# First transfers of a recurrent-plus-attention kernel: own semaphores, two queues, the recurrent bias as one row

**Profiler page.** How to read it: one execution, slowest core, us unless ns; L and a number is a source line. 1 busy time by engine, 2 the same in 40 slices (tenths; PEclk the granted TensorE clock), 3 DMA queues, 4 the chain that set the end, 5 groups by cost and what they waited for, 6 DMA issues and landing times.

```text
span 483.0 us, 11357 instructions
## 1 busy us (share of the span) xinstructions
PE 298.4 (62%) x4161; PEld 208.4 (43%) x4161; DVE 337.8 (70%) x1140; ACT 252.9 (52%) x568; POOL 140.0 (29%) x132
## 2 busy tenths in 40 slices
PE   4389799875043656645999988631006877888400
PEld 3155455453022344534667756621003655666400
DVE  0025758989989877775356645799988876677884
ACT  1123233220042876776899966747054556656734
POOL 2000354446423666544000000422001136462400
PEclk9577767565755987775799989986557899999855
DMA  4533720000000011101122343300000000000033
GB/s 110 130 89 85 168 62 5 3 1 1 0 0 24 25 26 37 36 24 38 32 72 75 84 113 81 94 2 1 0 1 0 2 0 1 1 1 1 1 87 88
DMA packets 35120, 19.34 MB, mean 40 GB/s; under 512 B 3488, under 2 KB 34240, under 8 KB 35072
## 3 DMA queue, kind: packets, MB, share of 16 engines
q1 hardware_dynamic: 35072, 18.71, 15.1%
HBM read 12.04 MB, written 6.65 MB: 39 GB/s over the span
## 4 chain that ended last, share of the span: by engine, by line
DVE 27%; issue 24%; PE 22%; POOL 9%; ACT 6%; SPq 5%; DMA 5%; POOLq 0%; DVEq 0%; ACTq 0%
PE ps L1744 7%; PE ps L1754 3%; PE ps L1731 2%; PE ps L1569 2%; PE ps L1674 2%; DMA Vb<-v_scratch 2%; ACT X L892 2%; DMA x_st<-in_x_dram 1%; POOL UP L674 1%; DVE R L1330 1%; DVE HS L1180 1%; PE ps L1659 1%; POOL QK L736 1%; POOL QK L741 1%; POOL QK L734 1%
## 5 line engine op out<-in xcount | busy, mean ns | idle before, releaser
L776 ACT ACTIVATE hsT<-ps 128x32 f32<-128x32 f32 x128 | 25.2, 197 | 77.6 <-PE ps L1569 77.6
L857 ACT ACTIVATE Pb<-ps 128x1024 f32<-128x1024 f32 x64 | 61.9, 1022 | 7.0 <-PE ps L1731 6.7
L1659 PE MATMUL ps<-ident,UP 128*128 128x128 f32 x64 | 13.4, 348 | 67.8 <-issue 35.9
L1569 PE MATMUL ps<-hsT,wh_sb 128*32 128x32 f32 x1016 | 40.3, 232 | 6.2 <-ACT hsT L776 3.5
L1682 PE MATMUL ps<-wqkv_sb,uT 128*128 128x384 f32 x64 | 30.1, 607 | 22.4 <-ACT uT L799 22.4
L1659 PEld LDWEIGHTS ps<-ident,UP 128*128 128x128 f32 x64 | 8.9, 174 | 74.0 <-issue 44.8
L726 POOL TENSOR_TENSOR QK<-QK,ada 128x512 f32<-128x512 f32 x8 | 11.8, 1478 | 99.7 <-DVE QK L1315 99.6
L1569 PEld LDWEIGHTS ps<-hsT,wh_sb 128*32 128x32 f32 x1016 | 24.6, 127 | 36.3 <-ACT hsT L776 35.3
L1744 PE MATMUL ps<-Pb,Vb 128*32 128x128 f32 x1024 | 37.2, 289 | 3.7 <-DMA Vb<-v_scratch 3.2
L1209 DVE COPY x_st<-ps 128x512 f32<-128x512 f32 x32 | 22.1, 691 | 24.7 <-PE ps L1744 24.7
L1812 PEld LDWEIGHTS ps<-w_sb,Pb 128*128 128x128 f32 x256 | 31.3, 192 | 6.7 <-issue 6.7
(11 more groups left out here) (260 smaller groups left out, 800.5 us busy)
## 6 DMA issues: line engine op xcount, KB each, us to landing
v_scratch<-Vaug SPq DMA_DIRECT2D x16, 144.0 KB, 2.5
Vb<-v_scratch SPq DMA_DIRECT2D x32, 72.0 KB, 2.1
x_st<-in_x_dram SPq DMA_DIRECT2D x32, 64.0 KB, 2.7
X<-in_x_dram SPq DMA_DIRECT2D x16, 128.0 KB, 3.6
o_scratch<-ob SPq DMA_DIRECT2D x32, 64.0 KB, 2.0
out_dram<-X SPq DMA_DIRECT2D x16, 128.0 KB, 2.5
ada<-ada_scratch SPq DMA_DIRECT2D x4, 384.0 KB, 5.7
U<-o_scratch SPq DMA_DIRECT2D x8, 128.0 KB, 2.8
```

Of the source, the lines that this page charges most:

```text
L776: A.activation(hsT[par][:, s * N:(s + 1) * N], ps[:, par, s * N:(s + 1) * N], ACT.Tanh).then_inc(h_ready, 1)
L857: A.activation(Pb[par][:, 2 * hf:2 * hf + 2, :, :].rearrange("p g j q -> p (g j q)"), ps[:, bank:bank + 2, :].rearrange("p g c -> p (g c)" ...
L1569: ins = mm(ps[c:c + 32, par, s * N:(s + 1) * N], wh_sb[:, c:c + 32], rhs, start=False, stop=s == STEPS - 1, skip_group_check=True)
L1659: ins = turn(ps[:, bank, k * P:(k + 1) * P], UP[par][:, k, 0:D], ident[:, :])
```

**Old kernel.**

| what | before |
|---|---|
| median of 3 runs | 484.74 us |
| the profiled execution: its own time, its span | 485.04 us, 483.0 us |
| busy in the span: PE, VectorE, ScalarE, GpSimd | 298.4, 337.8, 252.9, 140.0 us |
| chain that ended last, by engine | DVE 27%, issue 24%, PE 22%, POOL 9% |
| a transfer of `x` into `x_st`, issue to landing | 2.7 us (median of 32) |
| granted TensorE clock 0 to 17, 17 to 25, 25 to 40 us | 0.92, 0.50, 0.79 of full speed |

**Computes.**

```python
xW = jnp.einsum('ntd,dh->nth', x, Wx) + b
def step(prev_h, xw_t):
    next_h = jnp.tanh(prev_h @ Wh + xw_t)
    return (next_h, next_h)
_, hs = jax.lax.scan(step, h0, jnp.swapaxes(xW, 0, 1))     # h0 = cond
x = x + jnp.swapaxes(hs, 0, 1)
ada = t_emb @ w_ada + b_ada                                # t_emb = cond
sh_msa, sc_msa, g_msa, sh_mlp, sc_mlp, g_mlp = jnp.split(ada, 6, axis=-1)
xn = layer_norm(logmap0(x))
xm = expmap0(xn * (1 + sc_msa) + sh_msa)
...   # q, k, v, attention, output, residual
...   # the same with w_f1, w_f2, residual
```

**Modification.**

`rnn_w` is split into `cond_in`, `wx_in`, `wh_in` and `b_in`; `w_ada` and `b_ada` get `ada_w`. The four operands of the recurrence are issued by ScalarE's queue in place of SyncE's. The bias `b` is no longer repeated over 128 partitions: GpSimd clears the tile and one row is loaded (the other matmul operand holds a row of ones at partition 0 and zeros elsewhere, so only that row counts). GpSimd makes the identity first and the larger constants later; an unused tile goes. TensorE turns the condition ahead of `x`. The wait for all other weights moves to the first turn of `w1` in the last group, and to ScalarE behind its recurrence.

```diff
+            act.dma_start(cond_sb[:, :], cond).then_inc(cond_in, 16)
+            act.dma_start(wx_sb[:, :], Wx).then_inc(wx_in, 16)
+            act.wait_ge(b_cleared, 1)
+            act.dma_start(b_rows[0:1, :], b.unsqueeze(0)).then_inc(b_in, 16)
+            act.dma_start(wh_sb[:, :], Wh).then_inc(wh_in, 16)
...
             load_steps(0, 0)
-            sp.dma_start(wx_sb[:, :], Wx).then_inc(rnn_w, 16)
-            sp.dma_start(cond_sb[:, :], cond).then_inc(rnn_w, 16)
-            sp.dma_start(wh_sb[:, :], Wh).then_inc(rnn_w, 16)
-            sp.dma_start(b_rows[:, :], b.unsqueeze(0).broadcast_to([P, D])).then_inc(rnn_w, 16)
             load_steps(1, 1)
-            sp.dma_start(wada_sb[:, :], w_ada).then_inc(all_w, 16)
-            sp.dma_start(bada[:, :], b_ada.unsqueeze(0).broadcast_to([N, 6 * D])).then_inc(all_w, 16)
+            sp.dma_start(wada_sb[:, :], w_ada).then_inc(ada_w, 16)
+            sp.dma_start(bada[:, :], b_ada.unsqueeze(0).broadcast_to([N, 6 * D])).then_inc(ada_w, 16)
...
-            pe.wait_ge(pool_const, 5)
-            pe.wait_ge(pool_chain, 3)
+            pe.wait_ge(pool_chain, 2)
+            pe.wait_ge(cond_in, 16)
+            turn(ps[:, 2, 0:N], cond_sb[:, :], ident[0:N, 0:N]).then_inc(condT_ps, 1)
             x_transposes(0, 0, 1)
-            pe.wait_ge(rnn_w, 64)
-            turn(ps[:, 2, 0:N], cond_sb[:, :], ident[0:N, 0:N]).then_inc(condT_ps, 1)
+            pe.wait_ge(pool_first, 2)
+            pe.wait_ge(b_in, 16)
             for k in range(TILES):
                 bias(0, k)
+            pe.wait_ge(wx_in, 16)
             for k in range(TILES):
                 x_product(0, 0, k)
+            pe.wait_ge(wh_in, 16)
...
             def ada_piece(n):
                 if n == 0:
-                    pe.wait_ge(all_w, (12 + ROWG + CHUNKS) * 16)
+                    pe.wait_ge(ada_w, 32)
                     pe.wait_ge(h_ready, 1)
...
             def w1_transpose(c):
+                if c == 0:
+                    pe.wait_ge(all_w, (10 + ROWG + CHUNKS) * 16)
```

More of the change, by code:

```diff
@@ L170, in build @@
         carry = sb("carry", [P, 2])
-        ones = sb("ones", [P, 1])
         U0 = [sb(f"U0{i}", [P, TILES, D]) for i in range(2)]
@@ L232, in build @@
         ps = ctx.enter_context(nc.psum_tensor("ps", [P, 8, 512], F32))
-        rnn_w = sem("rnn_w")
+        cond_in, wx_in, wh_in, b_in, ada_w = (sem(n) for n in ("cond_in", "wx_in", "wh_in", "b_in", "ada_w"))
         all_w = sem("all_w")
@@ L242, in build @@
         pool_first = sem("pool_first")
+        b_cleared = sem("b_cleared")
         pool_chain = sem("pool_chain")
@@ L612, in _ @@
             G.memset(ident[:, :], 0.0).then_inc(pool_chain, 1)
+            G.memset(b_rows[:, :], 0.0).then_inc(b_cleared, 1)
+            pool.wait_ge(pool_chain, 1)
+            G.affine_select(out=ident[:, :], in_=ident[:, :], compare_op=ALU.not_equal, fill=1.0, base=0,
+                            pattern=[[-1, P]], channel_multiplier=1).then_inc(pool_chain, 1)
             G.memset(first_row[:, :], 0.0).then_inc(pool_first, 1)
             pool.wait_ge(pool_first, 1)
-            G.memset(first_row[0:1, :], 1.0).then_inc(pool_const, 1)
+            G.memset(first_row[0:1, :], 1.0).then_inc(pool_first, 1)
+            pool.wait_ge(pool_chain, 2)
+            G.tensor_copy(ident16[:, :], ident[:, :]).then_inc(pool_const, 1)
             G.memset(Vaug[:, :, :, :], 1.0).then_inc(pool_const, 1)
-            G.memset(ones[:, :], 1.0).then_inc(pool_chain, 1)
             for i in range(2):
@@ L621, in _ @@
                 G.memset(Vb[i][:, :], 0.0).then_inc(pool_const, 1)
[L622 to L626, removed]
             pool.wait_ge(ada_in, 16 * TILES)
@@ L778, in _ @@
             by_pairs(act, group)
+            act.wait_ge(all_w, (10 + ROWG + CHUNKS) * 16)
             act.wait_ge(w1T_ps, 1)
@@ L1040, in add_ada @@
                 all_rows = {0: 5, 1: 6}
-                dve.wait_ge(all_w, (12 + ROWG + CHUNKS) * 16)
+                dve.wait_ge(ada_w, 32)
                 for half, bank in all_rows.items():
@@ L1651, in _ @@
             w1_products()
+            pe.wait_ge(pool_const, 4)
             def u_transposes(j, par, bank, ready, copied, copies, done):
```

**Predicted.** The serial recurrence, TensorE and ScalarE taking turns, sets the order in the first 40 us. Gains of 7.7 and 2.2 us (9.9), cut to 7.2 by the wait for group 2's x, take 484.74 to 477.5 us, range 474.8 to 481.0.

**Effect.** The kernel now needs 1.6% less time.

The changed kernel takes 476.4 us (median of 4 runs, 475.6 to 477.45) against 484.35 us of the kernel before, run beside it (median of 4, 482.97 to 485.15). The ratio is 0.984 with a 95% interval of 0.9808 to 0.9872: faster by 1.6%, or 7.95 us by the medians. The profiled execution took 475.96 us, its span is 473.9 us (483.0 before).

What follows compares the result with a forecast made beforehand.

Steps and rivals of the forecast that it cites:

- The wait of 7.7 us goes: TensorE's first product with the condition weights no longer waits 7.7 us for the last of all weights, which it doesn't use.
- The start comes 2.2 us earlier: At the start, TensorE's bias matmuls follow the turns of x directly, no longer behind the repeated bias row: 2.2 us earlier.
- A new wait takes part of it back: TensorE's first turn of group 2's x, due at 22.1 us, waits for its landing at about 24.8: shift 7.2, not 9.9.
- Four issues less bring x forward by their 1.9 us: Four issues of about 0.47 us leave SyncE's queue, so group 2's x issue ends at about 22.1 us, not 23.94.
- No fixed event later absorbs the shift: From 75 us VectorE, 18.32 of 20 us full, starts its chain earlier by the same amount; nothing fixed later absorbs it.
- A lower clock for the recurrence could cost 9 us: TensorE's eight matmuls per step take 0.34 us, not 0.27: 9 us over 128 steps, about 487 us; slower by over 0.5%: 0.04.

**Why the prediction was right.**

The main cause of the 7.95 us is the wait of the first condition product for weights that it doesn't use. With that one wait put back into the changed kernel, the time was 480.82 us against 476.4, by the ratios to the kernel before 0.9935 against 0.984, and the first turn of the x of group 2 fell back from 24.86 to 30.32 us. Freed alone in the kernel before, it moved that turn from 31.98 to 26.95 us and gave 479.35 us.

- **The wait of 7.7 us goes.** It did: the product started at 15.28 us with no wait ahead of it. `w_ada` and `b_ada` stood near the front of the queue and had landed by 8.5 us.
- **The start comes 2.2 us earlier, as the bias matmuls follow the turns of x directly.** They did follow directly, but the gain was over-sized: the first recurrent step moved from 10.95 to 9.25 us, 1.70. The x of group 0 was turned at 4.79 us, not 4.42, and the `x Wx` products behind the bias took a little longer than before.
- **A new wait takes part of it back: the x of group 2, issued behind all other weights, lands at about 24.8 us, which makes a shift of 7.2 and not of 9.9.** This was the step that made the forecast good. The first turn of that x stood at 24.86 us, a shift of 7.12. The first trace of the changed kernel hides the reason: it shows only 0.28 us of wait on x, behind a hold of 2.13 us that no semaphore explains. But a second run of the same kernel had no such hold, waited 2.48 us for x, and had the turn at 24.91 us. The landing of x sets the place, and the hold only fills the same gap. With the start held back by 1.03 us the turn was not later (24.36 us) and the time was 475.88 against 475.98 us. That the landing was met to 0.1 us is in part luck: the forecast added a median landing of 2.7 us to an end of the issues at 22.1. The issues ended at 21.71 us in one profile and at 22.71 in the other, and the last piece landed 3.11 and 2.16 us behind, at 24.82 and 24.87 us.
- **Four issues less bring x forward by their 1.9 us.** Right in size: the transfer behind the first two loads of x, `w_ada`, is issued at 4.50 us in place of 6.39, and the last piece of the x of group 2 lands, by the trace's own records, at 24.82 us (24.87 in the second profile) in place of 26.77. Four small transfers put back into the queue took 1.20 us of it, and the first turn came 0.89 us later. The freed wait alone gives a first turn at 26.95 us and the whole change 24.86; of these 2.09 us, 0.89 are shown to be queue length. What makes the rest (the remainder of the queue, the bytes of the repeated bias row, the second queue) was not separated.
- **No fixed event later absorbs the shift.** Right: the shift was 7.12 us at the first turn, 7.2 at the last state added to x (113.1 to 105.9) and 7.3 at the first product of the attention weights (231.3 to 224.0). In the second profile it was 7.07, 8.3 and 9.3 us. VectorE stayed close to full (17.83 of 20 us) and simply started earlier.
- **A lower clock for the recurrence could cost 9 us.** It did not. Steps at the lower level of the clock, 1.2 GHz, were there (granted clock 0.50 from 20 to 30 us, a step's eight matmuls 0.34 us in place of 0.27), but over the whole recurrence the busy time of these matmuls went from 40.3 to 40.6 us, and the clock over the span from 0.776 to 0.769. The 9 us also took all 128 steps of the kernel before to be at 0.27 us; its 40.3 us over 127 steps are 0.32 us each, so a part of them ran at the lower clock already.

The sum of 7.2 us was the shift of the recurrence in the first profile. The further 0.7 us of the medians (7.95), and the 9.1 us between the two profiled spans, are not put down to the change: the two profiles of the changed kernel differ by 1.1 us at the last state and by 2.8 us in the stretch from first to last product of the attention weights (64.9 and 67.7 us, 67.9 before).

**What to carry to other kernels.**

A semaphore that counts many transfers makes its first reader wait for the last of them: give the operands that are read early one of their own, and put the wait for the rest where the first of the rest is read. Before adding up what such waits free, look for the next operand in the same queue: here x, issued behind all weights, took back a quarter of what was freed, and issuing it earlier brought its turn forward by another 1.7 us (24.86 to 23.15). Moving the start of a stage counts only if the operand that arrives last moves with it.

**What the runs showed of the hardware.**

TensorE's hold without a named wait was not expected. In the five runs that issue the change's sequence on TensorE with the condition wait freed, it stood in the `x Wx` matmuls of the next group for 2.13, 1.27, 1.10 and 0.20 us, and was not shown in one; the program on TensorE was the same but for one early wait. In the kernel before with only the condition wait freed it was 1.84 us. The page of the profile counts 29 packets and 0.48 MB on an instruction queue, and in the traces each has 16384 bytes. The traces point to code loading: in all six profiles the first of these packets ends 1.45 to 1.61 us before the 450th matmul or weight load that the trace records for TensorE, and it is this instruction that the hold stands before (packet to 18.02 us, instruction at 19.60 in the change; 15.98 and 17.54 in its second profile, where the packet came early and no hold is shown). In the kernel before, the packet came in during the wait of 7.7 us (to 19.57 us) and the instruction stood only at 27.64. No run moved the packet on purpose, so the cause is read from these traces and not tested, and why the packet comes when it does stays open. The Trainium skill, "Runtime: NRT & Kernel Launch", section "Instruction fetch mechanics", says that engines refill their instructions in blocks of 16 KiB over a DMA queue of their own and that this is mostly hidden. The packet size of these traces agrees; by the reading above one of the 29 packets was not hidden, with a hold of up to 2.13 us.

The Trainium skill, "Trainium Kernel Development and Optimization", section "Key Constraints", says that issuing transfers from several engines saves only issue time, since all run on the same DMA engines. The runs agree as to the issue time: with four issues moved to ScalarE's queue, SyncE issued `w_ada` 1.89 us earlier (6.39 to 4.50), and four small issues put back into SyncE's queue moved it by 1.14 us and the first turn of the x of group 2 by 0.89. Whether the second queue does anything more was not tested.

Late in the program the time of the same code varies as well: the stretch of the attention products took 64.9 us in one profile of the changed kernel and 67.7 us in another, a difference of 2.8 us beside a whole gain of 7.95 us.
